# Router logits as four column-strip products with stationary router weights, summed by one more product

## What was changed

The router weights become the stationary operand, padded with zeros from 8 to 32 columns. Each of the four blocks of the contraction goes to its own strip of 32 output partitions, as a product of its own (start and stop both set), moving the 128 tokens of `x2T`. ScalarE copies the 128x128 result to `partial`, between `aqT` and exponentials 1. After the turning of probabilities 0, a further f32 product with `partial` as the stationary operand and a 0/1 matrix `pick` (128x8) as the moving one sums the four strips and turns the result to 128 tokens x 8 experts. `pick` is made once by a reduction of the identity; the padded weights are zeroed once before their load.

The diff, without the declarations of the new semaphores (`wr_zeroed`, `parts_done`, `partial_done`):

```diff
@@ -422,7 +422,9 @@
         def sem(name):
             return ctx.enter_context(nc.semaphore(name))
 
-        wr = sb("wr", [P, KT, EXPERTS])
+        wr = sb("wr", [P, KT, P // KT])
+        pick = sb("pick", [P, P // KT])
+        partial = sb("partial", [P, T])
         eps = sb("eps", [P, 1])
         minus_half = sb("minus_half", [P, 1])
         qk_scale = sb("qk_scale", [P, 1])
...
@@ -517,7 +519,8 @@
         @block.sync
         def _(sp):
             sp.dma_start(w_stage[:, :], packed[EXPERTS]).then_inc(stage_in, 16)
-            sp.dma_start(wr[:, :, :], router_t.rearrange("(k p) e -> p k e", p=P)).then_inc(w_in, 16)
+            sp.wait_ge(wr_zeroed, 1)
+            sp.dma_start(wr[:, :, 0:EXPERTS], router_t.rearrange("(k p) e -> p k e", p=P)).then_inc(w_in, 16)
 
             def body(ahead, norm, fit, proj, score, out, route):
                 if route.yes:
@@ -536,6 +539,7 @@
 
         @block.gpsimd
         def _(pool):
+            pool.memset(wr[:, :, :], 0.0).then_inc(wr_zeroed, 1)
             pool.memset(eps[:, :], LN_EPS).then_inc(const_made, 1)
             pool.memset(minus_half[:, :], -0.5).then_inc(const_made, 1)
             for b in range(2):
@@ -611,7 +615,7 @@
                 if route.yes:
                     act.wait_ge(x2_turned, route.next)
 
-                    after(act, logits_done, route.i)
+                    after(act, parts_done, route.i)
                     after(act, x2T_out[route.b], (route.i // 2) * 16 if isinstance(route.i, int) else (route.i - route.b) * 8)
                     act.activation(x2T[route.b][:, :, :], bank[1][:, :].rearrange("p (k t) -> p k t", k=KT), ACT.Copy).then_inc(x2T_done, 1)
                 if score.yes:
@@ -620,6 +624,11 @@
                     act.wait_ge(aq_turned, out.next)
                     after(act, projected, out.i)
                     act.activation(aqT[:, :, :], bank[0][:, :].rearrange("p (k t) -> p k t", k=KT), ACT.Copy, bias=-ROUNDER).then_inc(aqT_done, 1)
+                if route.yes:
+
+                    act.wait_ge(parts_done, route.next)
+                    after(act, logits_done, route.i)
+                    act.activation(partial[:, :], bank[3][:, 0:T], ACT.Copy).then_inc(partial_done, 1)
                 if score.yes:
                     exponentials(1)
                     copy_probs(0)
@@ -648,7 +657,8 @@
 
             dve.tensor_scalar(qk_scale[:, :], w_scale[:, 0:1], w_scale[:, 1:2], DH**-0.5, ALU.mult, ALU.mult).then_inc(dve_const, 1)
             dve.memset(carried_b[:, :], 0.0).then_inc(dve_const, 1)
-            dve.wait_ge(dve_const, 2)
+            dve.tensor_reduce(pick[:, :], ident[:, :].rearrange("p (k e) -> p e k", k=KT), X_AXIS, ALU.add).then_inc(dve_const, 1)
+            dve.wait_ge(dve_const, 3)
 
             carriers = (residual_done, stats2_done, rows_scaled, stats_done, gate_done, top_v_done)
 
@@ -762,6 +772,7 @@
         def _(pe):
             pe.wait_ge(const_made, 4)
             pe.wait_ge(w_in, 16)
+            pe.wait_ge(dve_const, 3)
             def turn(to, tile, identity):
                 for k in range(KT):
                     mm = pe.transpose(to[:, k * T:(k + 1) * T], tile[:, k * P:(k + 1) * P], identity[:, :])
@@ -823,10 +834,14 @@
                         pe.wait_ge(V_done, proj.next)
                     after(pe, e_done, route.i)
                     for k in range(KT):
-                        mm = pe.matmul(bank[3][:, 0:EXPERTS], x2T[route.b][:, k, :], wr[:, k, :], start=(k == 0), stop=(k == KT - 1))
-                    mm.then_inc(logits_done, 1)
+                        at = slice(P // KT * k, P // KT * (k + 1))
+                        mm = pe.matmul(bank[3][at, 0:T], wr[:, k, :], x2T[route.b][:, k, :], start=True, stop=True)
+                    mm.then_inc(parts_done, 1)
                 if score.yes:
                     turn_probs(0)
+                if route.yes:
+                    pe.wait_ge(partial_done, route.next)
+                    pe.matmul(bank[3][:, 0:EXPERTS], partial[:, :], pick[:, 0:EXPERTS], start=True, stop=True).then_inc(logits_done, 1)
                 if out.yes:
                     pe.wait_ge(aqT_done, out.next)
                     if proj.yes:
```

More of the change, by code:

```diff
@@ L475, in attend @@
         stage_in = sem("first_stage_in")
-        w_in, const_made, dve_const = sem("wr_in"), sem("const_made"), sem("dve_const")
+        w_in, wr_zeroed, const_made, dve_const = sem("wr_in"), sem("wr_zeroed"), sem("const_made"), sem("dve_const")
         names = ("rows_scaled stats_done moments_done eps_added rstd_done y_done absmax_done dequant_done quant_done v_scaled z_done"
@@ L480, in attend @@
                  " inv_done attn_done absmax2_done dequant2_done quant2_done o_scaled z2_done aq_turned aqT_done projected residual_done"
-                 " stats2_done moments2_done eps2_added rstd2_done x2_done x2_turned x2T_done logits_done neg_logit_done e_done e_inv_done"
+                 " stats2_done moments2_done eps2_added rstd2_done x2_done x2_turned x2T_done parts_done partial_done logits_done neg_logit_done e_done e_inv_done"
                  " gate_done top_v_done top_i_done gates_kept").split()
@@ L489, in attend @@
          inv_done, attn_done, absmax2_done, dequant2_done, quant2_done, o_scaled, z2_done, aq_turned, aqT_done, projected, residual_done,
-         stats2_done, moments2_done, eps2_added, rstd2_done, x2_done, x2_turned, x2T_done, logits_done, neg_logit_done, e_done, e_inv_done,
+         stats2_done, moments2_done, eps2_added, rstd2_done, x2_done, x2_turned, x2T_done, parts_done, partial_done, logits_done, neg_logit_done, e_done, e_inv_done,
          gate_done, top_v_done, top_i_done, gates_kept) = s.values()
```

## What the kernel has to compute

```python
logits = jnp.einsum('bsd,ed->bse', x, Wr)      # x: 32 x 128 x 512, Wr: 8 x 512
scores = jax.nn.softmax(logits, axis=-1)
topk_scores, topk_idx = jax.lax.top_k(scores, K)
```

## Baseline

| what | value |
|---|---|
| time, median of 3 | 1680.46 us (1678.54 to 1683.79) |
| time of the profiled execution, its span | 1679.54 us, 1677.7 us |
| PE, PEld, DVE, ACT busy over the span | 93%, 81%, 68%, 55% |
| stretch of the attention stage, 400 to 600 us: PE, PEld | 200.00 us, 176.45 us |
| the same stretch: DVE, ACT, POOL | 182.16 us, 160.29 us, 49.32 us |
| the same stretch: granted clock, DMA share | 1.00, 0.11 |
| router products (line 826): 256 records | first at 329.6 us, last at 720.0 us |

### One profiled run, no edit

The page is one execution under the profiler, slowest core; times in us unless marked ns, Lnnn a source line. Parts: engine busy times, 40 slices in busy tenths (PEclk is TensorE's granted clock), DMA queues, the critical chain, the costliest instruction groups (busy, mean ns, idle before and its releaser), DMA issues.

```text
span 1677.7 us, 34598 instructions
## 1 busy us (share of the span) xinstructions
PE 1567.0 (93%) x11652; PEld 1362.8 (81%) x11652; DVE 1138.0 (68%) x2228; ACT 927.3 (55%) x1902; POOL 505.4 (30%) x517
## 2 busy tenths in 40 slices
PE   1798886999999999969999999999999999999997
PEld 0354443888888888769999999999999999999996
DVE  2687786789989999665334666666666666656655
ACT  4976674678877887632222555555555555522221
POOL 4665542222222222006711222222222221033433
PEclk9999999899999999879999999999999999999999
DMA  9999991011101101132111577677776767543365
GB/s 324 309 337 340 336 323 59 14 46 43 39 38 44 44 38 45 45 114 67 38 39 45 182 241 244 240 244 253 247 242 234 237 238 231 199 151 113 120 220 186
DMA packets 89872, 274.48 MB, mean 164 GB/s; under 512 B 12640, under 2 KB 13152, under 8 KB 89696
## 3 DMA queue, kind: packets, MB, share of 16 engines
q1 hardware_dynamic: 70688, 223.71, 38.4%
q0 software_dynamic: 17024, 45.97, 9.0%
q10 hardware_dynamic: 2112, 4.19, 0.8%
HBM read 228.14 MB, written 45.69 MB: 163 GB/s over the span
## 4 chain that ended last, share of the span: by engine, by line
PE 56%; DMA 0%; DVE 0%; POOL 0%; POOLq 0%; issue 0%; ACT 0%
PE up_ps L1324 12%; PE up_ps L1322 12%; PE up_ps L1323 12%; PE down_ps L1322 6%; PE down_ps L1323 6%; PE down_ps L1324 6%; PE xT_ps L1366 2%; DMA comb<-slot_rows,slot_i 0%; DMA xr<-x_turned 0%; DVE H L1272 0%; POOL comb L1124 0%; POOLq L903 0%; DVE xT_lo L1189 0%; ACT xT_hi L1139 0%; DVE H L1264 0%
## 5 line engine op out<-in xcount | busy, mean ns | idle before, releaser
L1322 PE MATMUL up_ps<-xT_hi,w_hi 128*128 128x256 f32 (+1 forms) x1704 | 484.1, 284 | 8.4 <-DVE xT_lo L1189 8.4
L1324 PE MATMUL up_ps<-xT_hi,w_lo 128*128 128x256 f32 (+1 forms) x1704 | 481.3, 282 | 0.0
L1323 PE MATMUL up_ps<-xT_lo,w_hi 128*128 128x256 f32 (+1 forms) x1704 | 479.3, 281 | 0.0
L1322 PEld LDWEIGHTS up_ps<-xT_hi,w_hi 128*128 128x128 f32 (+1 forms) x1704 | 308.6, 181 | 10.0 <-DVE xT_lo L1189 8.5
L1323 PEld LDWEIGHTS up_ps<-xT_lo,w_hi 128*128 128x128 f32 (+1 forms) x1704 | 308.6, 181 | 1.2
L1324 PEld LDWEIGHTS up_ps<-xT_hi,w_lo 128*128 128x128 f32 (+1 forms) x1704 | 308.5, 181 | 0.0
L1194 DVE TENSOR_TENSOR w_lo<-w_stage,w_hi 128x1408 fp32r<-128x1408 f32 (+1 forms) x123 | 201.4, 1664 | 123.5 <-ACT w_hi L1144 123.3
L1116 POOL DMA_INDIRECT xr<-x_rows,slot_tokens x78 | 120.5, 1545 | 441.5 <-PE xT_ps L1366 362.1
L1171 ACT ACTIVATE h_hi<-h 128x256 fp32r<-128x256 f32 (+1 forms) x213 | 89.0, 418 | 239.0 <-DVE h L1287 239.0
L279 DVE TENSOR_TENSOR W<-W,norm_ps 128x1000 f32<-128x1000 f32 x128 | 147.1, 1189 | 55.5 <-PE norm_ps L354 55.3
L1167 ACT ACTIVATE act_g<-up_ps 128x256 f32<-128x256 f32 (+1 forms) x213 | 79.6, 373 | 185.7 <-PE up_ps L1324 185.7
(11 more groups left out here) (184 smaller groups left out, 2655.9 us busy)
## 6 DMA issues: line engine op xcount, KB each, us to landing
W<-table_t SPq DMA_DIRECT2D x32, 2000.0 KB, 17.3
w_stage<-packed SPq DMA_DIRECT2D x80, 704.0 KB, 6.5
w_stage<-packed SPq DMA_DIRECT2D x40, 768.0 KB, 5.2
slot_rows<-y_rows SPq DMA_DIRECT2D x39, 512.0 KB, 6.7
xr<-x_turned SPq DMA_DIRECT2D x32, 512.0 KB, 3.6
x_rows<-x SPq DMA_DIRECT2D x32, 256.0 KB, 2.0
x_turned<-x2T SPq DMA_DIRECT2D x32, 256.0 KB, 2.0
out<-H SPq DMA_DIRECT2D x32, 256.0 KB, 3.9
```

Of the source, the lines that this page charges most:

```text
L1322: pe.matmul(out, a_hi, b_hi, start=first, stop=False)
L1323: pe.matmul(out, a_hi, b_lo, start=False, stop=False)
L1324: return pe.matmul(out, a_lo, b_hi, start=False, stop=last)
```

## Timing with the edit

The edit hardly moved the run time (+0.24%).

The kernel after took 1683.9 us (median of 22 runs, 1681.29 to 1688.57), the kernel before beside it 1680.15 us (23 runs): ratio 1.0024, 95% interval 1.0017 to 1.0030, so 4.0 us slower (0.0024 x 1680), between 2.9 and 5.0 us. The profiled execution of the kernel after took 1683.08 us, its span is 1681.3 us.

The account below looks back on a forecast made before the run. The prediction took each attention step to be bound by TensorE's 6.7 us, the turn and ScalarE's unbroken run. ScalarE's added copy, 31 x 0.2 = 6.2 us, with TensorE's saving off the path, gave 1687 us, range 1680 to 1694.

Parts of the forecast that it names:

- The cycle is TensorE's 6.7 us, the turn, and ScalarE's unbroken run: Attention step of 12.69 us: TensorE runs densely for 6.7 us, then the turn, then ScalarE from x2T to the turned-probabilities copy.
- TensorE saves 0.36 us a step, but beside the path: Router in the attention step: 0.87 us of records become 0.29 plus 0.22 us, beside ScalarE's run, so no gain.
- ScalarE's copy costs 0.2 us a step, 31 times: 6.2 us: Copy of the 128x128 partials before the exponentials: 0.28 us long, 0.2 us after overlap, over some 31 steps 6.2 us.
- slower by over 0.3%: Whole kernel: the outcome given chance 0.57, against 0.33 for within 0.3% and 0.1 for faster by over 0.3%.
- VectorE has the slack for later logits: Attention step: later logits also hold VectorE, which was taken to have the slack; no cost was counted.
- If TensorE's own work bounds the step, 11.5 us are saved: Attention step, strongest opposite case: ScalarE's copy fits idle time, 32 x 0.36 = 11.5 us saved, ending at 1669 us.
- Set-up: Making the new operands once, a memset and a small reduction: claimed to cost nothing visible.

## Afterwards

### Why the prediction was right in its mechanism and a little high in its size

**The main cause.** The change made the kernel 4.0 us slower because its copy of the 128x128 partials stands in ScalarE's unbroken run of the step, and that run is on the path. With a copy of the same size put alone into the old kernel at the same place the kernel took 1682.84 us (ratio 1.0023, steps 0.178 us longer); with one as large put where ScalarE idles it took 1678.96 us (ratio 1.0005, steps as before the change); with the copy of the changed kernel moved to VectorE and all else of the change kept it took 1678.51 us (ratio 0.9996, steps as before the change).

**"The cycle is TensorE's 6.7 us, the turn, and ScalarE's unbroken run": right.** Before and after, TensorE takes 6.70 us from the head products behind ScalarE's copy to the next turn of x2. From ScalarE's `x2T` copy to those head products it took 5.21 us before and 5.38 us after. The prediction had TensorE meet ScalarE's run at the copy of turned probabilities just ahead of those head products. The wait that the profile records lies 2 us earlier, before the turning of probabilities 1, which needs exponentials 1: 0.28 us before the change (at 509.57) and 0.26 us after it (at 512.41), and from there to the head products both kernels take 2.0 us. The copy that the prediction named ends 0.07 us before them in one trace and 0.06 us in the other; whether it binds too, no run separates. The new copy stands ahead of both, so its cost is the same. These two timelines alone would also allow a delay that comes through the logits; the copy put alone into the old kernel ruled that out.

**"TensorE saves 0.36 us a step, but beside the path": right that it is beside the path.** That PE is busy for 93% of the span says nothing of what its time is worth. With two of the four router products left out, TensorE's group shrank from 1.01 to 0.56 us and 28 steps took 355.49 us in place of 355.52 us. In the changed kernel the four strips take 0.43 us from first start to last end against 1.01 us, and the summing product delays the next group by 0.24 us (511.38 to 511.62), which leaves some 0.34 us, close to the forecast 0.36 us. The freed time went into waiting: the turning of probabilities 0 started 0.54 us after the strips, held by exponentials 0. The Trainium skill ("TensorEngine Tiling (Array Packing)", Performance Considerations) suggests exchanging stationary and moving operand and tiling by columns where the moving side is short, and it warns that after that speed-up the evacuation of PSUM may become the bottleneck. The trace agrees with the first: 1.01 us fell to 0.43 us. As to the second, the copy of the results out of PSUM (the memory that the products are written to) is what made the kernel slower, but not because TensorE had become faster: put alone into the old kernel, with TensorE's work as before, it cost as much.

**"ScalarE's copy costs 0.2 us a step, 31 times: 6.2 us": the term that was mis-sized.** I had read the length of an equal copy, 0.28 us, and guessed how much of it overlaps the next operation. In the trace the copy lasts 0.31 us, but the next exponential starts 0.16 us after it. The steps grew by 0.168 us; 31 steps of that are 5.2 us. The count of 31 was about right: 28 steps grew by 4.69 us in all, in the next one the part from `x2T` to the head products grew by 0.17 us (5.21 to 5.38 us), the one after it by 0.16 us (11.51 to 11.67 us) and the last by 0.08 us, together 5.1 us. The rest is a term that the prediction did not have, TensorE's clock in one stretch (below): behind the head products of that first of the last three steps, up to the next `x2T` copy, the kernel before took 7.85 us (689.23 to 697.08) and the changed one 6.47 us (694.40 to 700.87), 1.4 us less, of which 0.9 us in the scores alone. 5.1 - 1.4 = 3.7 us at the last `x2T` copy of these profiles (their spans differ by 3.6 us), and 4.0 us over the runs. The forecast of 1687 us was 3 us high; the range held, but the likeliest case that I named, slower by over 0.3%, did not come: the ratio is 1.0024, with 1.0030 as the upper end.

**"VectorE has the slack for later logits": right.** It waited 0.82 to 0.89 us for the logits in a step where it had waited 0.15 us, and got it back at its later waits: the one for the head products, some 0.40 us before, fell to 0.16 to 0.20 us, and its wait for the exponentials of the logits, 0.17 to 0.22 us, disappeared. With the copy moved to VectorE, the steps are as long as before though it still waits 0.48 us for the logits; for the full delay of the change, the copy put alone into the old kernel, where the logits come no later, lengthened the steps as much (0.178 against 0.168 us), so the delay adds nothing to them that shows.

**"If TensorE's own work bounds the step, 11.5 us are saved": refuted.** Leaving out two of the four router products in the old kernel should by that have saved some 14 us, and it saved nothing that can be measured (1678.59 us, ratio 0.9997, 0.9985 to 1.0009).

**Set-up: nothing visible, as said.** The first `x2T` copy stands at 328.50 us before and at 328.81 us after; over the four experiments it stands between 322.70 and 327.94 us, a spread far wider than this difference, though none of them changes the stage ahead of it.

### What to carry to other kernels

Look for the engine whose operations follow one another without a gap between two waits of the busier engine: there the busier engine only keeps pace, its freed time turns into waiting, and any operation added to the gap-free run is paid in full, in every step. Price such an addition by the distance between the starts of neighbouring operations, not by its duration, and before adding it look for the place where that engine idles, or for another engine with idle time: here ScalarE's 1.48 us before the V product took a copy of the same size for nothing, and so did VectorE. A restructured product that needs its result copied once more can only be worth it if the product was on the path.

### What the runs showed of the hardware that was not expected

- Four f32 products with 128x32 weights on four column strips, each moving 128 columns, take 0.43 us as a group from first start to last end, against 1.01 us for four f32 products with 128x128 weights moving 8 columns, both at a granted clock of 1.00. A strip's weight load lasts 108 ns on average in that step, one of the old products' 192 ns. The Trainium skill ("TensorEngine Tiling (Array Packing)", Key Properties) says that a change of the tiling mode drains TensorE. The K projection before the router, whose start to the router's start was 0.89 us, took 0.98 us to the strips' start, which would fit it; the cause of those 0.09 us was not tested.
- ScalarE's 128x128 copy lasts 0.31 us in the record and takes 0.16 us of its time; the exponentials of the same size take 0.25 us each (four in 1.00 us, 509.53 to 510.53).
- One stretch shows what the clock can do to so small a difference. In the step after the 28 that were compared, TensorE stands still for 1.17 us before the scores, in all six profiles. Windows of the two traces that begin at the `x2T` copy before this (PE busy, PEld, DVE, ACT, POOL, granted clock, DMA share, GB/s), before:

```profile
684.00:697.00 13.00, 11.79 (x117) 10.80 (x116) 9.16 (x29) 8.24 (x25) 0.73 (x2) 0.88 0.11 42
```

and after:

```profile
689.00:700.00 11.00, 9.79 (x114) 8.34 (x113) 8.10 (x27) 7.68 (x25) 0.73 (x2) 1.00 0.13 49
```

The scores behind that idle time, before and after:

```profile
693.91 2.09 PE L804 MATMUL S<-K_T,QT 32*128 32x128 f32 x32 [1.17 <-DVE attn L755]
```

```profile
699.07 1.17 PE L815 MATMUL S<-K_T,QT 32*128 32x128 f32 x32 [1.17 <-DVE attn L765]
```

The granted clock is 0.88 in the one stretch, so that part of it ran at the lower level of 1.2 GHz, and 1.00 in the other, all at 2.4 GHz. The same 32 records took 2.09 us and 1.17 us. In the profiles of the kernels with the copy in idle time, with half the router and with the copy on VectorE they took 2.09 us, in that of the copy alone 1.73 us. One profile can't tell whether the changed kernel avoids the slow clock there in every run, but the mean granted clock is on record for each execution: 0.9855 on average over 24 of the changed kernel and over 10 of the one with the copy alone, 0.9845 over 31 of the kernel before, and 0.9843 to 0.9846 over 10 each of the other three. A difference of 0.001 between levels of 1 and 0.5 is 0.001 / 0.5 x 1680 = 3.4 us less at the lower level (an estimate), about what the stretch of before holds (0.12 / 0.5 x 13 = 3.1 us). So the two kernels with longer steps seem to keep the higher level there in many of their runs; why is open.
